# Two more score sums on VectorE, two fewer collects on TensorE, and a new order of the products around them

**Trace summary.** How to read it: one execution, slowest core, us unless ns; L and a number is a source line. 1 busy time by engine, 2 the same in 40 slices (tenths; PEclk the granted TensorE clock), 3 DMA queues, 4 the chain that set the end, 5 groups by cost and what they waited for, 6 DMA issues and landing times.

```text
span 82.9 us, 1525 instructions; the slowest of 8 cores (82.3 to 82.9 us)
## 1 busy us (share of the span) xinstructions
PE 77.6 (94%) x543; PEld 69.5 (84%) x543; DVE 64.6 (78%) x100; ACT 43.4 (52%) x107; POOL 57.0 (69%) x64
## 2 busy tenths in 40 slices
PE   4987999999999999999999999999999999999930
PEld 4755889999999996999999999996788888887820
DVE  2063507785586699998999999999898999999860
ACT  6244369756764766795435854663240084565200
POOL 0000089999999899969799999999670279983000
PEclk9999999999999999999999999999999999999999
DMA  1969999998589995679893200000004992003225
GB/s 37 228 176 275 291 322 308 228 184 250 127 263 270 394 336 188 206 181 236 266 293 118 106 0 0 0 0 0 4 0 79 186 207 43 0 0 121 99 111 176
DMA packets 7447, 13.07 MB, mean 158 GB/s; under 512 B 912, under 2 KB 1296, under 8 KB 7440
## 3 DMA queue, kind: packets, MB, share of 16 engines
q1 hardware_dynamic: 6912, 11.93, 49.1%
q0 software_dynamic: 528, 1.05, 7.2%
HBM read 11.93 MB, written 1.05 MB: 157 GB/s over the span
## 4 chain that ended last, share of the span: by engine, by line
PE 81%; DMA 8%; SPq 2%; POOL 2%; DVE 1%; ACT 1%; issue 1%; DVEq 0%
PE ps_q L356 26%; PE ps_k L356 25%; DMA raw<-in_wk 8%; PE ps_k L459 4%; PE ps_k L454 4%; PE ps_k L455 4%; PE ps_o L417 3%; PE ps_o L454 3%; PE ps_q L454 2%; PE ps_o L455 2%; PE ps_o L459 2%; PE ps_q L455 2%; PE ps_q L459 2%; POOL wk_lo L821 2%; SPq L317 1%; PE ps_s L428 1%
## 5 line engine op out<-in xcount | busy, mean ns | idle before, releaser
L821 POOL TENSOR_TENSOR wk_lo<-raw,wk_hi 128x512 fp32r<-128x512 f32 x7 | 9.1, 1305 | 9.8 <-ACT wk_hi L523 9.8
L661 DVE SCALAR_TENSOR_TENSOR score_terms_apart<-ps_q,biases,keys 128x768 f32<-128x768 f32 x10 | 10.1, 1014 | 3.1 <-PE ps_q L356 1.9
L681 DVE SCALAR_TENSOR_TENSOR value_terms_apart<-keys,key_to_value,ps_s 128x768 f32<-128x768 f32 x12 | 11.9, 1006 | 0.2 <-PE ps_s L428 0.2
L547 ACT ACTIVATE keys<-ps_k,neg_cond_key 128x257 f32<-128x257 f32 (+1 forms) x16 | 7.7, 479 | 7.9 <-PE ps_k L356 7.9
L356 PE MATMUL ps_q<-x_hi,wq_hi 128*128 128x256 f32 x64 | 10.5, 284 | 0.4 <-ACT wq_hi L523 0.4
L356 PE MATMUL ps_k<-x_hi,wk_lo 128*128 128x258 f32 (+1 forms) x64 | 10.6, 285 | 0.4 <-DVE wk_lo L631 0.2
L356 PE MATMUL ps_k<-x_lo,wk_hi 128*128 128x258 f32 (+1 forms) x64 | 10.7, 285 | 0.0
L356 PE MATMUL ps_k<-x_hi,wk_hi 128*128 128x258 f32 (+1 forms) x64 | 10.7, 286 | 0.0
L356 PE MATMUL ps_q<-x_hi,wq_lo 128*128 128x256 f32 x64 | 10.6, 285 | 0.0
L356 PE MATMUL ps_q<-x_lo,wq_hi 128*128 128x256 f32 x64 | 10.4, 281 | 0.0
L821 POOL TENSOR_TENSOR wo_lo<-raw,wo_hi 128x512 fp32r<-128x512 f32 x8 | 10.3, 1295 | 0.1
(11 more groups left out here) (100 smaller groups left out, 165.6 us busy)
## 6 DMA issues: line engine op xcount, KB each, us to landing
raw<-in_wk SPq DMA_DIRECT2D x8, 256.0 KB, 6.2
raw<-in_wq SPq DMA_DIRECT2D x8, 256.0 KB, 6.3
raw<-in_wv SPq DMA_DIRECT2D x8, 256.0 KB, 6.1
raw<-in_wo SPq DMA_DIRECT2D x8, 256.0 KB, 5.3
x_raw<-in_xT SPq DMA_DIRECT2D x4, 264.0 KB, 5.6
raw<-in_x SPq DMA_DIRECT2D x4, 256.0 KB, 4.5
raw<-in_bo POOLq DMA_DIRECT2D x1, 1024.0 KB, 10.6
out<-raw SPq DMA_DIRECT2D x3, 256.0 KB, 2.1
```

Source lines behind the costliest of these rows:

```text
L547: act.activation(dst, src, ACT.Identity, bias=neg_cond_key[:, c:c + 1]).then_inc(k_ready, 1)
L661: dve.scalar_tensor_tensor(dst, each_tap(ps_q[n % 2][:, 0:HALF]), bq[:, c:c + 1], window(c, h), ALU.add, ALU.mult).then_inc(score_term_rea ...
L681: dve.scalar_tensor_tensor(dst, window(c, h).rearrange("p j (b n) -> p b n j", b=2), key_to_value[:, c:c + 1], alpha, ALU.add, ALU.mult).t ...
L821: pool.tensor_tensor(w_lo[w][:, c, :], raw_slot(item), w_hi[w][:, c, :].bitcast(F32), ALU.subtract).then_inc(w_low_pool, 1)
```

**Old kernel.**

| what | value |
|---|---|
| time, median of 3 runs | 85.14 us (85.02 to 85.37) |
| the profiled execution: its own time, and its span on the slowest core | 84.69 us, 82.9 us |
| TensorE (PE) busy | 77.6 us, 94% |
| VectorE (DVE) busy | 64.6 us, 78% |
| GpSimd (POOL) busy | 57.0 us, 69% |
| ScalarE (ACT) busy | 43.4 us, 52% |
| granted TensorE clock | 0.997 to 1.0 of full speed on the 8 cores |
| from 40 to 50 us | PE 10.00, DVE 10.00, ACT 5.58, POOL 9.34 us busy |
| from 50 to 60 us | PE 10.00, DVE 9.63, ACT 4.46, POOL 8.83 us busy |
| from 60 to 70 us | PE 10.00, DVE 9.54, ACT 3.76, POOL 5.30 us busy |
| TensorE's share of the chain that ended last | 81% |

**Task.**

```python
q = (x @ WQ_w + WQ_b).reshape(Bx, Lx, nh, d)          # 16 heads of 64, x is (4, 1024, 512)
k = (x @ WK_w + WK_b).reshape(Bx, Lx, nh, d)
ak = (ax @ WK_w + WK_b).reshape(Bx, 1, nh, d)
av = (ax @ WV_w + WV_b).reshape(Bx, 1, nh, d)
pad_k = jnp.pad(k, ((0, 0), (1, 1), (0, 0), (0, 0)))
k_shift = jnp.stack([pad_k[:, t:Lx + t] for t in range(3)], axis=3)
...
K = jnp.concatenate([akb, k_shift], axis=3)
V = jnp.concatenate([avb, k_shift], axis=3)
scores = jnp.einsum('blhd,blhjd->blhj', q, K) / jnp.sqrt(jnp.float32(d))
alphas = jax.nn.softmax(scores, axis=-1)
att = jnp.einsum('blhj,blhjd->blhd', alphas, V).reshape(Bx, Lx, nh * d)
return x + att @ WO_w + WO_b
```

**Patch.** VectorE adds all 8 terms of the first half and 7 of the second, so that 1 and 2 collects remain. The first half's collect moves behind the queries (1,0), keys (1,3) move ahead of the first spread, and the two key banks are used in turns up to there. Of the first half's outputs the second tile goes first; the second half's outputs take the high products of both tiles first, then the low ones. VectorE's order is changed around the added sum of the second half.

```diff
--- before.py
+++ after.py
@@ -86,10 +86,10 @@
 LAST_CS = (NC - 1,)
 
 
-SUMMED = 7
+SUMMED = 8
 FIRST_COLLECTS = 1 + NC - SUMMED
 
-SECOND_SUMMED = 6
+SECOND_SUMMED = 7
 SECOND_COLLECTS = 1 + NC - SECOND_SUMMED
 SECOND_SLOTS = (0, 1, 2, 1, 2, 1, 2, 3)
 
@@ -271,7 +271,7 @@
 
         def key_bank(n):
 
-            return ps_k[n % 2 if n < NC + 2 else 0]
+            return ps_k[n % 2 if n < NC + 4 else 0]
 
         def score_slot(h, c):
 
@@ -381,7 +381,7 @@
                 if (h, c) == (1, 0):
                     before.append(((0, 1, 0), second_x_low_ready, 1))
                 if n >= 2:
-                    pe.wait_ge(k_ready, n - 1 if n < NC + 3 else n)
+                    pe.wait_ge(k_ready, n - 1 if n < NC + 5 else n)
                 cols = slice(0, XCOLS) if h == 0 else slice(1, HALF + 1)
                 dst = key_bank(n)[:, 0:XCOLS if h == 0 else HALF]
                 mm, ended = three_passes(dst, weights("k", c), tokens(h, cols), before, ks, **order)
@@ -442,23 +442,32 @@
                 if c == NC - 1:
                     mm.then_inc(o_done, 1)
 
-            def output_of(h, c, t):
+            def high_products(h, c, t):
                 pe.wait_ge(att_hi_ready, SEQ[h, c] + 1)
-                if h == 0 and t == 0:
+                if h == 0 and t == 1:
                     pe.wait_ge(w_hi_ready, SPLIT.index(("o", c)) + 1)
                     pe.wait_ge(*low_done(("o", c)))
                     if c == 0:
-                        pe.wait_ge(score_sum_ready, SUMMED - 1 + SECOND_SUMMED - 1)
+                        pe.wait_ge(score_term_ready, 2 * NC - 1)
+                elif h == 0 and c == 0:
+                    pe.wait_ge(score_sum_ready, SUMMED - 1 + SECOND_SUMMED - 1)
                 dst = ps_o[2 * h + t][:]
-                hi, lo = (part[h][:, c, t * P:(t + 1) * P] for part in (att_hi, att_lo))
+                hi = att_hi[h][:, c, t * P:(t + 1) * P]
                 pe.matmul(dst, hi, w_hi["o"][:, c, :], start=c == 0, stop=False)
                 pe.matmul(dst, hi, w_lo["o"][:, c, :], start=False, stop=False)
-                if t == 0:
+
+            def low_product(h, c, t):
+                if h == 0 or t == 1:
                     pe.wait_ge(att_ready, SEQ[h, c] + 1)
                 ended = c == (LAST_CS[0] - 1 if (h, t) == (1, 1) else NC - 1)
-                mm = pe.matmul(dst, lo, w_hi["o"][:, c, :], start=False, stop=ended)
+                lo = att_lo[h][:, c, t * P:(t + 1) * P]
+                mm = pe.matmul(ps_o[2 * h + t][:], lo, w_hi["o"][:, c, :], start=False, stop=ended)
                 if ended:
                     mm.then_inc(o_done, 1)
+
+            def output_of(h, c, t):
+                high_products(h, c, t)
+                low_product(h, c, t)
 
             pe.wait_ge(warm_set, 1)
             warm_up(WARM)
@@ -478,39 +487,46 @@
                 queries_of(0, c)
             pe.wait_ge(x_hi_ready, ACT_X_PIECES)
             keys_of(1, 0, passes=PASSES[0::2], last=last)
-            for cc in range(SUMMED - 1, NC):
-                collect_scores(0, cc)
             queries_of(1, 0, passes=PASSES[0::2], last=last)
+            collect_scores(0, NC - 1)
             keys_of(1, 0, passes=PASSES[1:2], last=last)
             queries_of(1, 0, passes=PASSES[1:2], last=last)
-            for c in range(1, NC):
+            keys_of(1, 1)
+            queries_of(1, 1)
+            keys_of(1, 2)
+            keys_of(1, 3)
+            spread_weights(0)
+            queries_of(1, 2)
+            queries_of(1, 3)
+            for c in range(4, NC):
                 keys_of(1, c)
-                if c == 2:
-                    spread_weights(0)
                 queries_of(1, c)
 
-            for c in range(NC - 3):
+            for c in range(3):
+                output_of(0, c, 1)
+            for c in range(5):
                 output_of(0, c, 0)
-                if c == 2:
+                if c == 0:
                     for cc in range(SECOND_SUMMED - 1, NC):
                         collect_scores(1, cc)
-            for c in range(4):
+            for c in range(3, 5):
                 output_of(0, c, 1)
             spread_weights(1)
-            output_of(0, NC - 3, 0)
-            for c in range(4, NC - 2):
+            for c in range(5, NC):
                 output_of(0, c, 1)
-            for c in range(NC - 2, NC):
                 output_of(0, c, 0)
-                output_of(0, c, 1)
 
             pe.wait_ge(k_ready, 2 * NC)
             for c in range(NC - 1):
-                output_of(1, c, 0)
-                output_of(1, c, 1)
+                for t in range(2):
+                    high_products(1, c, t)
+                for t in (1, 0):
+                    low_product(1, c, t)
 
             for c in LAST_CS:
-                output_of(1, c, 0)
+                high_products(1, c, 0)
+                pe.wait_ge(att_ready, SEQ[1, c] + 1)
+                low_product(1, c, 0)
             for n in range(len(LAST_COLS)):
                 for c in LAST_CS:
                     last_rows_of(c, n)
@@ -564,7 +580,7 @@
                 if (h, c) in COPIES:
                     n = COPIES.index((h, c))
                     if n == 0:
-                        act.wait_ge(k_ready, NC + 2)
+                        act.wait_ge(k_ready, NC + 4)
                     else:
                         act.wait_ge(att_ready, SEQ[COPIES[n - 1]] + 1)
                     if (h, c) == LATER_COPIES[0]:
@@ -653,7 +669,7 @@
 
                     dve.wait_ge(scores_collected, FIRST_COLLECTS)
 
-                    dve.wait_ge(score_sum_ready, SUMMED - 1 + (0, 0, 0, 1, 2, 3, 4, 4)[c])
+                    dve.wait_ge(score_sum_ready, SUMMED - 1 + (0, 0, 0, 1, 2, 3, 4, 5)[c])
                 dve.wait_ge(q_done, n + 1)
                 dve.wait_ge(k_ready, n + 1)
                 if n == 0:
@@ -728,7 +744,7 @@
 
             def add_residual(t):
 
-                dve.wait_ge(o_done, (1, 2, 4, 3)[t])
+                dve.wait_ge(o_done, (2, 2, 4, 3)[t])
                 dve.wait_ge(resid_ready, 16)
                 rows = raw_slot(("x", t))
                 return dve.tensor_tensor(rows, ps_o[t][:], rows, ALU.add)
@@ -782,12 +798,13 @@
             value_low(0, 2)
             score_terms(1, 5)
             value_terms(0, 5)
+            score_terms(1, 6)
             sum_scores(1, 5)
+            value_terms(0, 6)
             value_low(0, 3)
-            score_terms(1, 6)
-            value_terms(0, 6)
+            sum_scores(1, 6)
+            score_terms(1, 7)
             value_low(0, 4)
-            score_terms(1, 7)
             value_terms(0, 7)
             logits_shifted(1)
             value_low(0, 5)
```

**Forecast.** The prediction took TensorE's unbroken chain and a nearly full VectorE as the bounds from 30 us on. VectorE's added 1.74 us, less waits of 0.22, 0.34 and 0.35 us, left 0.83 us: 85.14 + 0.85 = 86.0 us, between 85.2 and 86.7.

**After the run.** Change in run time: +1.7%.

The changed kernel takes 86.68 us (median of 5, 86.49 to 87.05) against 85.1 us before (85.02 to 85.37), a ratio of 1.0172 (95% interval 1.0139 to 1.0204). That is slower by about 1.5 us (1.58 us by the two medians), where 0.85 us was forecast. Times are compared only between executions in which no core was granted a lowered clock. The profiled execution took 87.05 us; its slowest core has a span of 85.3 us, the other seven 84.1 to 84.5 us.

A forecast was written before the change was run, and what follows sets the result against it.

The forecast's parts named there:

- Two collects fewer free TensorE of 0.88 us: On TensorE, one collect fewer in each half was to remove 0.48 + 0.41 = 0.88 us.
- TensorE then waits about 0.3 us for the first sum and 0.9 us for the second: TensorE was to wait 0.3 us at the first half's collect, some 0.9 us at an output product writing the sums' bank.
- Each sum costs VectorE 0.87 us: On VectorE, two more sums, 0.87 us each to the next instruction, were to add 1.74 us ahead of the second softmax.
- VectorE absorbs 0.22 us ahead of the second score term of the second half: VectorE's 0.22 us wait on TensorE before the second half's second score term was to absorb part of the added sums.
- Keys (1,3) ahead of the spread move it about as far as VectorE moves anyway: Placing keys (1,3) ahead of the spread was to move it by some 1 us, about as far as VectorE moves anyway.
- VectorE absorbs 0.34 us ahead of the second maximum: VectorE's 0.34 us wait on TensorE before the second maximum was to absorb part of the added sums.
- So VectorE is 1.18 us late at the second spread: VectorE was to reach the second spread 1.74 - 0.22 - 0.34 = 1.18 us later, the last low part about as much.
- The end takes up 0.35 us of it: VectorE's 0.35 us wait before the last residual sums was to take up some of the delay, leaving 0.83 us.
- the order as a whole: On TensorE, second tile first and high products first were only to keep it filled in between; no size given.
- The time, 86.0 us: Whole kernel: 85.14 + 0.85 = 86.0 us, between 85.2 and 86.7; chance of slower 0.70.
- The rival: VectorE is never waited for at the end; TensorE gives back all 0.88 us, for 84.3 us; chance of faster 0.13.

**Why the prediction was right in direction and short in size.**

The main cause: the change takes work from TensorE and gives more of it to VectorE, which is nearly as full as TensorE from the first softmax on, so the two added sums cost more than the two collects gave. The stretch from the second half's first key product to the last product took 48.48 us before. With only the order changed it took 48.87 us, with two collects fewer and no sum added (the terms of two chunks left out) 48.30 us, with the sums 49.67 us: 0.39 us paid for the order, 0.57 us gained, 1.37 us paid for the sums. The whole is 1.19 us in this stretch, and the kernel went from 85.1 to 86.68 us. Moments below are counted from that first key product; a maximum is the first step of a half's softmax.

- **Two collects fewer free TensorE of 0.88 us.** Somewhat too much. The remaining collects hold TensorE for 0.57 and 0.90 us, where 0.95 and 1.22 us were held before: 0.70 us. Dividing a group of collects by their number was the error: those that stay cost more than their share, 0.57 and 0.90 us where 0.48 and 0.81 us had been reckoned.
- **TensorE then waits about 0.3 us for the first sum and 0.9 us for the second.** Held, the second wait a little shorter: TensorE stood idle for 0.36 and 0.73 us, 1.09 us together, more than the collects gave back.
- **Each sum costs VectorE 0.87 us.** Held for the second half's sum, whose successor starts 0.87 us after it. That is the largest single part: with this sum alone taken back the stretch shrank from 49.67 to 48.98 us. The Trainium skill, in "VectorE: DVE Perf Modes", section on the TRN2 errata, gives (N + 151) / 0.96 ns for a float32 addition of two tensors, an estimate of 957 ns for 768 elements; the trace agrees with 0.95 to 0.97 us. For the first half's sum the mechanism was another one: the change also moved the collects behind the queries (1,0), which alone makes VectorE wait 1.14 us ahead of the first maximum, and the sum fills that wait. With the first half's sum alone taken back the stretch shrank by only 0.12 us.
- **VectorE absorbs 0.22 us ahead of the second score term of the second half.** This step failed, together with the next one. Nothing was absorbed: the first maximum started 1.05 us later (2.07 to 3.12 us), and VectorE waited for TensorE again behind it, 0.15 us for the queries (1,0) and 0.37 us for the spread.
- **Keys (1,3) ahead of the spread move it about as far as VectorE moves anyway.** Wrong. Some 1 us was reckoned, but the products of keys (1,3) alone take 1.43 us, and the spread went from 8.25 to 9.79 us, 1.54 us later. With the spread ahead of keys (1,3) again, the first value terms start at 9.92 us instead of 10.42 us and with no wait, and the stretch is 0.49 us shorter.
- **VectorE absorbs 0.34 us ahead of the second maximum.** Held: that wait is gone after the change. It returns (0.33 us) when the second half's sum and the place of the spread are both undone, with a stretch of 48.81 us; but there TensorE too is late, and its collects for the second half start at 27.32 us instead of 26.55 us.
- **So VectorE is 1.18 us late at the second spread.** Mis-sized: the second spread starts 1.63 us later (32.01 to 33.64 us). The missing part is the first half's: the first value terms start 1.30 us late where 0.87 - 0.22 = 0.65 us had been reckoned. That the last low part is late by about as much held: it starts 14.27 us behind the second spread before and after, so it is 1.63 us late too (46.28 to 47.91 us).
- **The end takes up 0.35 us of it.** Nearly: of the 1.63 us at the last low part 1.19 us is left at the last residual sums (47.12 to 48.31 us), so 0.44 us is taken up. But the order as a whole, forecast only to keep TensorE filled, was no neutral filler: alone it made the kernel slower by a ratio of 1.0056 (1.0008 to 1.0105). In the new order one more group of output products stands ahead of the second half's collects, which with the order alone start 0.84 us later than before.
- **The time, 86.0 us.** The direction and the main mechanism held, and 86.68 us lies within the forecast 85.2 to 86.7 us, but by only 0.02 us: that it lies inside is luck. The terms left 0.83 us (the sum then took 0.85 us), where 1.58 us was measured. Of the 0.75 us between them 0.36 us lies in the stretch (1.19 instead of 0.83 us) and comes from the first half's delay. The rest lies outside it and is not explained by any run: in the profile after, the stretch began 0.63 us later than before, a delay that arose in the first 11 us, ahead of everything that was changed.

The rival, that TensorE's unbroken chain would give back all it lost, fell with the idle times: the chain is broken in two places, both times by a sum that VectorE delivers late. With the second half's sum and the place of the spread both undone the stretch is still 0.33 us longer than before. The traces put this down to TensorE: its collects for the second half come 0.77 us later, behind four groups of output products instead of three (0.69 us a group), and VectorE waits for them; the end then takes up 0.44 us. No run moved these collects back, so this is read from the traces and not shown by a run. No run put back the first half's sum and the place of its collect together either, so how its delay divides between the two stays open.

**What to carry to other kernels.**

When two engines are both full over a stretch, price a shift of work on both: two collects were worth 0.57 us to TensorE, and the two sums that replaced them cost VectorE 1.37 us. Count an idle gap once: the 0.34 us ahead of the second maximum could pay for no more than 0.34 us of delay, and ask whether a new order moves the work that ends the gap. Undone one at a time, the second half's sum and the place of the spread gave 0.69 and 0.49 us, together only 0.86 us, since TensorE's collects then came last. And when an instruction of one engine is moved behind work of its own (the spread behind keys (1,3), 1.43 us of products), ask when the other engine will be ready for it, not whether the first one stays busy.

**What the runs showed of the hardware.**

A VectorE instruction that waited for what the one just ahead of it wrote started later than an independent one. The first half's last term and its sum started 33.71 - 32.66 = 1.05 us apart, two independent terms 40.40 - 39.46 = 0.94 us apart, for the same 1.02 us instruction: some 0.1 us for each such pair.

TensorE's granted clock differed between chips. On one of them, in the kernel with the second half's sum and the place of the spread both taken back, it was 1.00 in the first 10 us, in which TensorE was busy for 8.62 us, 0.93 in the next 10 (9.71 us busy) and 0.81 from 20 to 31 us (busy throughout), so in part at the lower of its two levels (1.2 and 2.4 GHz). The kernel before took 89.55 to 90.25 us there, where its median was 84.72 us at a clock of 1.0. With only the first half's sum taken back the kernel took 89.45 and 89.71 us there; the ranges overlap, so whether the exchange is worth more at the lower clock is not shown.
